# Moving a test of the feed-forward weights from the first chunk into the self attention of a two-layer decoder

### What is the reference?

```python
def _L0_ffn_ref(x, w1_w, w1_s, w2_w, w2_s, h1_w, h1_s, h2_w, h2_s, w3_w, w3_s):
    D_IN, D_HID = (256, 1024)
    def _ternary(key, shape):
        return jax.random.randint(key, shape, -1, 2).astype(jnp.float32)
    def _tlin(x, w, s):
        return jnp.einsum('bsi,oi->bso', x, w) * s
    h = jax.nn.silu(_tlin(x, w1_w, w1_s)) * _tlin(x, w2_w, w2_s)
    h = jax.nn.gelu(_tlin(h, h1_w, h1_s), approximate=False)
    h = jax.nn.gelu(_tlin(h, h2_w, h2_s), approximate=False)
    return _tlin(h, w3_w, w3_s)
...
# reference(): the parts of the first layer
x = _layernorm(x + self_attention(x))          # 16 heads of 16, 2 x 1024 tokens
x = _layernorm(x + cross_attention(x, ctx))
x = _layernorm(x + _L0_ffn_ref(x, ...))
# setup_inputs(): each of the five weight matrices is _ternary (-1, 0 or 1) times 8
```

### Which lines change?

GpSimd loads the 24 weight units once during the self attention, into the same ring of three buffers, and for each takes the lower 16 bits of every number as an integer, converts it to float and adds it to a running sum of 128x1024. This is done in slots 2 to 25. Behind the last slot the sum is folded in ten steps to one column. The feed-forward stage turns this column into the branch's number ahead of chunk 0, and both branches hold all four chunks; the sums of ScalarE and the waits for them are gone. GpSimd's slots are written out one by one instead of in a loop.

```diff
@@ stage_attention, gpsimd
+            pool.memset(low_bits[:], 0.0).then_inc(low_sum, 1)
...
+            def load_weights(u):
+                src = G.ffn_units[u] if u < WIDE else G.ffn_w3[u - WIDE]
+                pool.dma_start(G.w_raw[:, u % RW, 0:1024 if u < WIDE else 512], src).then_inc(weights_in[u % RW], 16)
+
+            def collect_low_bits(u):
+                cols = 1024 if u < WIDE else 512
+                pool.wait_ge(weights_in[u % RW], 16 * (u // RW + 1))
+                half = G.w_raw[:, u % RW, 0:cols].bitcast(U16).rearrange("p (c two) -> p c two", two=2)[:, :, 0]
+                pool.wait_ge(low_sum, u + 1)
+                pool.tensor_copy(low_half[:, 0:cols], half).then_inc(low_cast, 1)
+                pool.wait_ge(low_cast, u + 1)
+                pool.tensor_tensor(low_bits[:, 0:cols], low_bits[:, 0:cols], low_half[:, 0:cols], ALU.add).then_inc(low_sum, 1)
+
+            def check_weights(u):
+                collect_low_bits(u)
+                if u + RW < UNITS:
+                    load_weights(u + RW)
...
-            run_slots(pool, 0, SLOTS - 1, 2, SLOTS - 3, slot)
+            for u in range(RW):
+                load_weights(u)
+            for c in range(SLOTS):
+                slot(Slot(0, c))
+                if 2 <= c < 2 + UNITS:
+                    check_weights(c - 2)
             normalise(Slot(0, SLOTS - 1))
+            for step in range(10):
+                half = 512 >> step
+                pool.wait_ge(low_sum, UNITS + 1 + step)
+                pool.tensor_tensor(G.low_max[:] if half == 1 else low_bits[:, 0:half], low_bits[:, 0:half],
+                                   low_bits[:, half:2 * half], ALU.add).then_inc(low_sum, 1)
+            pool.wait_ge(low_sum, UNITS + 11)
             pool.wait_ge(filed, SLOTS)
@@ stage_ffn0, tensor
-            chunk(0, True)
             pe.wait_ge(exact_col, 1)
             pe.transpose(pp[0:1, 0, 0:P], exact[:], G.ident[:]).then_inc(exact_row, 1)
             pe.wait_ge(exact_done, 1)
             all_exact = pe.value_load(exact_i[0:1, 0:1], min_val=0, max_val=1)
             with pe.If(all_exact == 1):
+                chunk(0, False)
                 with pe.Fori(1, CHUNKS) as c:
                     chunk(c, False)
             with pe.Else():
+                chunk(0, True)
                 with pe.Fori(1, CHUNKS) as c:
                     chunk(c, True)
@@ stage_ffn0, scalar
-            def sum_low(u):
-                act.wait_ge(w_lo_done, u + 1)
-                if u > 0:
-                    act.wait_ge(low_summed, u)
-                act.activation(low_abs[:, 0:cols(u)], w_lo[:, u % RW, 0:cols(u)].bitcast(F32), ACT.Abs,
-                               accum_out=low_sum[:, u:u + 1]).then_inc(low_summed, 1)
...
-                    if first:
-                        sum_low(u)
@@ stage_ffn0, vector
-                    if first:
-                        dve.wait_ge(low_summed, u + 1)
...
-                if first:
-                    dve.tensor_reduce(low_all[:], low_sum[:], AX_X, ALU.add).then_inc(low_summed, 1)
-                    dve.wait_ge(low_summed, UNITS + 1)
-                    dve.tensor_scalar(exact[:], low_all[:], 0.0, None, ALU.is_equal).then_inc(exact_col, 1)
-                    dve.wait_ge(exact_row, 1)
-                    dve.tensor_reduce(exact_f[:], pp[0:1, 0, 0:P], AX_X, ALU.min).then_inc(exact_row, 1)
-                    dve.wait_ge(exact_row, 2)
-                    dve.tensor_copy(exact_i[:], exact_f[:]).then_inc(exact_done, 1)
...
+            dve.tensor_scalar(exact[:], G.low_max[:], 0.0, None, ALU.is_equal).then_inc(exact_col, 1)
+            dve.wait_ge(exact_row, 1)
+            dve.tensor_reduce(exact_f[:], pp[0:1, 0, 0:P], AX_X, ALU.min).then_inc(exact_row, 1)
+            dve.wait_ge(exact_row, 2)
+            dve.tensor_copy(exact_i[:], exact_f[:]).then_inc(exact_done, 1)
             split_x(0)
             for u in range(RW):
                 split_lo(dve, 0, u)
```

More of the change, by code:

```diff
@@ L27 @@
 U32 = mybir.dt.uint32
+U16 = mybir.dt.uint16
 P = 128
@@ L514, in stage_attention @@
         recip, filed, values_in = sem("recip"), sem("filed"), sem("values_in")
+        low_bits, low_half = sb("low_bits", [P, 1024], F32), sb("low_half", [P, 1024], F32)
+        low_sum, low_cast, weights_in = sem("low_sum"), sem("low_cast"), [sem(f"weights{r}") for r in range(RW)]
+        WIDE = UNITS - UNITS_D
         block = st.enter_context(nc.Block())
@@ L1601, in stage_ffn0 @@
         y_made, y_done, y_step, y_normed = sem("y_made"), sem("y_done"), sem("y_step"), sem("y_normed")
-        low_summed, exact_col, exact_row, exact_done = sem("low_sum"), sem("exact_col"), sem("exact_row"), sem("exact")
-        low_sum, low_abs = sb("low_sum", [P, UNITS], F32), sb("low_abs", [P, 1024], BF16)
-        low_all, exact_f = sb("low_all", [P, 1], F32), sb("exact_f", [1, 1], F32)
+        exact_col, exact_row, exact_done = sem("exact_col"), sem("exact_row"), sem("exact")
+        exact_f = sb("exact_f", [1, 1], F32)
         stats, mv, rstd = sb("stats", [P, 4, 6], F32), sb("mean_var", [P, 2, 4], F32), sb("rstd", [P, 2, 4], F32)
@@ L1612, in each_chunk @@
         def each_chunk(eng, chunk):
-            chunk(0, False, True)
+            chunk(0, False)
             with eng.Fori(1, CHUNKS - 1) as c:
@@ L1623, in load, with chunk @@
                 sp.dma_start(raw[:, u % RW, 0:n], src).then_inc(w_in[u % RW], 16)
-            def chunk(c, last, first=False):
+            def chunk(c, last):
                 for u in range(UNITS - RW * last):
@@ L1776, in chunk @@
                                        scale=G.ffn_s[:, 2 + layer, m:m + 1]).then_inc(hi_done, 1)
-                        if first:
-                            sum_low(UNITS_A + layer * UNITS_BC + m)
                         free_hi(c, UNITS_A + layer * UNITS_BC + m, last)
@@ L1782, in chunk @@
                 for v in range(UNITS_D):
-                    if first:
-                        sum_low(UNITS_A + 2 * UNITS_BC + v)
                     free_hi(c, UNITS_A + 2 * UNITS_BC + v, last)
@@ L1861, in chunk @@
                         next_lo(UNITS_A + layer * UNITS_BC + m)
-                        if not first and layer == 0 and 1 <= m <= 5:
+                        if not (isinstance(c, int) and c == 0) and layer == 0 and 1 <= m <= 5:
                             finish(c - 1, m - 1)
@@ L2500, in __init__ @@
         self.ffn_s = sb("ffn_s", [P, 4, MB], F32)
+        self.low_max = sb("low_max", [P, 1], F32)
         self.tok, self.tok_once, self.tok_f = sb("tok", [P, MT], U32), sb("tok_once", [P, MT], U32), sb("tok_f", [P, MT], F32)
```

### Where does the old version spend its time?

How to read it: one execution, slowest core, us unless ns; L and a number is a source line. 1 busy time by engine, 2 the same in 40 slices (tenths; PEclk the granted TensorE clock), 3 DMA queues, 4 the chain that set the end, 5 groups by cost and what they waited for, 6 DMA issues and landing times. The chain is left out here.

```text
span 1628.9 us, 27125 instructions
## 1 busy us (share of the span) xinstructions
PE 1306.4 (80%) x8413; PEld 737.7 (45%) x8413; DVE 1052.4 (65%) x2078; ACT 885.6 (54%) x1547; POOL 221.1 (14%) x386
## 2 busy tenths in 40 slices
PE   5589999999987277699989999979425668874885
PEld 1222333333234033578878788854114333343663
DVE  4588888888826276543356666626988557744547
ACT  3357777777765166475666757526512336543232
POOL 0000000000000011020020202023660100022400
PEclk9579999999997699799999999989767769986897
DMA  8522222222102321132233434300000431104001
GB/s 289 150 59 58 62 63 60 64 62 63 54 1 61 99 73 36 39 104 93 89 119 127 155 123 160 123 8 1 0 0 1 112 69 54 46 14 146 7 1 65
DMA packets 84763, 118.52 MB, mean 73 GB/s; under 512 B 24777, under 2 KB 53834, under 8 KB 84178
## 3 DMA queue, kind: packets, MB, share of 16 engines
q1 hardware_dynamic: 84306, 116.58, 23.0%
q0 software_dynamic: 384, 1.05, 0.2%
HBM read 98.01 MB, written 19.30 MB: 72 GB/s over the span
## 5 line engine op out<-in xcount | busy, mean ns | idle before, releaser
L761 DVE TENSOR_REDUCE a_neg_max<-a_ps_max 128x1 f32<-128x1024 f32 x256 | 312.2, 1223 | 47.1 <-PE a_ps_max L626 31.8
L718 ACT ACTIVATE AT<-a_ps_ring 128x512 f32<-128x512 f32 x512 | 277.9, 595 | 84.8 <-PE a_ps_ring L634 83.4
L1652 PE MATMUL f_ps_h<-f_h_hi,f_w_hi 128*128 128x512 f32 x640 | 252.4, 394 | 9.5 <-DVE f_w_lo L1643 4.4
L1652 PE MATMUL f_ps_h<-f_h_lo,f_w_hi 128*128 128x512 f32 x640 | 251.1, 392 | 0.0
L626 PE MATMUL a_ps_max<-a_k_pairs,a_q_pairs 64*128 64x512 bf16 x512 | 191.4, 396 | 15.7 <-DMA a_k_pairs<-k_parts 9.5
L669 PE MATMUL a_ps_out<-AT,a_values 128*32 128x256 f32 x2048 | 164.5, 393 | 4.8 <-ACT a_out_raw L735 3.9
L630 PE MATMUL a_ps_ring<-a_q_pairs,a_k_pairs 64*128 64x512 bf16 x512 | 164.2, 385 | 1.3 <-DMA a_q_rest<-a_max_rows 0.8
L634 PE MATMUL a_ps_ring<-a_q_rest,a_k_rest 34*128 34x512 bf16 x512 | 161.9, 381 | 0.0
L1643 DVE TENSOR_TENSOR f_w_lo<-w_raw,f_w_hi 128x1024 fp32r<-128x1024 f32 (+1 forms) x96 | 111.7, 1165 | 52.9 <-ACT f_w_hi L1638 52.8
L1652 PEld LDWEIGHTS f_ps_h<-f_h_hi,f_w_hi 128*128 128x128 f32 x640 | 121.4, 190 | 39.0 <-DVE f_w_lo L1643 4.8
L1652 PEld LDWEIGHTS f_ps_h<-f_h_lo,f_w_hi 128*128 128x128 f32 x640 | 121.3, 189 | 25.1
(11 more groups left out here) (342 smaller groups left out, 2378.3 us busy)
## 6 DMA issues: line engine op xcount, KB each, us to landing
w_raw<-in_ffn_units SPq DMA_DIRECT2D x80, 512.0 KB, 3.2
a_q_pairs<-q_parts SPq DMA_DIRECT2D x128, 64.0 KB, 1.8
a_k_pairs<-k_parts SPq DMA_DIRECT2D x128, 64.0 KB, 1.8
qx_parts<-p_split_parts SPq DMA_DIRECT2D x32, 192.0 KB, 2.4
k_parts<-ps_split_parts SPq DMA_DIRECT2D x32, 128.0 KB, 2.4
a_k_rest<-k_parts SPq DMA_DIRECT2D x64, 64.0 KB, 1.8
w_raw<-in_ffn_w SPq DMA_DIRECT2D x16, 256.0 KB, 2.6
wmat<-in_wmat SPq DMA_DIRECT2D x1, 3584.0 KB, 15.1
```

The source lines that it names most:

```text
L718: act.activation(probs[:, t % EB, h * CH:(h + 1) * CH], ring[:, bank(f"S{t}{h}"), :], ACT.Exp).then_inc(exp_done, 1)
L761: dve.tensor_reduce(neg_max[:, n.ring(), m:m + 1], pm[:, m % 2, :], AX_X, ALU.max, negate=True).then_inc(max_done, 1)
L1652: mm = pe.matmul(out, w[:, slot, wcols], x, start=(first and n == 0), stop=(last and n == len(pairs) - 1))
```

### What were the times without the change?

| | us |
|---|---|
| median of 3 runs | 1628.12 (1625.06 to 1629.11) |
| profiled execution, its own time | 1630.63 |
| span of its profile | 1628.9 |
| TensorE busy | 1306.4 (80% of the span) |
| VectorE busy | 1052.4 (65%) |
| ScalarE busy | 885.6 (54%) |
| GpSimd busy | 221.1 (14%) |

### What did the forecast say?

The prediction took TensorE to set the pace in the feed-forward stage. Saving 44 us there, less 1 us for the test and 4.5 us for the fold, gave some 39 us net: 1589 us, range 1580 to 1602 us.

### What happened to the run time?

The kernel now needs 0.58% more time.

The changed kernel took 1636.01 us (median of 13 runs, 1631.97 to 1640.17) against 1625.31 us before (13 runs, 1619.14 to 1633.13): ratio 1.0058, 95% interval 1.0038 to 1.0078. By the medians it is slower by 10.7 us, where 39 us less were forecast.

What follows compares the result with a forecast made beforehand.

Steps and rivals of the forecast that it cites:

- fits, with the weight loads two or three slots ahead: Self attention: GpSimd's added work, about 5.4 us in a slot of some 12.4 us, fits; no cost put on the loads.
- The feed-forward saving: Feed-forward stage: 38 us from chunk 0's third pass, 4.9 us at the branch, 1.1 us of clock; sum 44 us.
- The 1 us allowed for the test ahead of chunk 0: Ahead of chunk 0: the test chain, beside ScalarE's split of the first weights, was allowed 1 us.
- The fold at the end of self attention: Behind the last normalisation: ten halvings with nothing left to hide them, about 4.5 us.
- GpSimd's work: Self attention: a conversion and an addition of 1024 columns in 24 slots, about 5.4 us a slot.
- The way to "slower" named in the prediction: Self attention: GpSimd's work or loads hold up VectorE, 3.9 us more in each of 24 slots, kernel near 1684 us.
- the outcome it held for 3 in 100: Whole kernel: the change makes it slower, chance 0.03, against 0.96 for faster and 0.01 for within 0.3%.

### Why was the prediction wrong?

**The main cause.** The forecast was a gain of 39 us; the kernel became 10.7 us slower because self attention grew by 41.7 us. In each slot (the work on one head) SyncE loads the queries and keys of a later head in eight transfers of 64 KB. GpSimd's 512 KB weight load was issued among them, mostly 0.3 us ahead of the last one, and TensorE stood waiting for these transfers in nearly every slot: 32.4 us from 100 to 410 us, against 3.6 us before. With 21 of the 24 weight loads taken out and all of GpSimd's arithmetic left in, these waits were 3.8 us, self attention ended within 1.6 us of its old time, and the kernel took 1593.05 us against 1629.81 us before. With every load kept and only issued about 0.8 us later against SyncE's transfers, 0.5 us behind the last of them, the kernel took 1602.46 us.

**The step that failed.** The prediction wrote that the work "fits, with the weight loads two or three slots ahead", and so put the cost of the loads at nothing. It cost 41.7 us of self attention. The step looks at when a weight is needed, not at what its load does to others on the way. The mean DMA share of 0.21 says nothing of that either: when the load came, the share already stood near 0.5. SyncE's transfers had hardly any slack: the last was issued at 215.85 us, lands 1.8 us later by the median, and was needed at 217.80 us. In the changed kernel one was issued at 217.03 us, and TensorE could go on only at 220.92 us. The Trainium skill, "DMA: Bandwidth & Descriptors", section "Issuing engines are not separate DMA queues", states that transfers started by different engines run on the same 16 DMA engines and interleave. The trace agrees: loads issued by GpSimd delayed those issued by SyncE, with 32.4 us of waits against 3.8 us without them.

**It is the order that counts.** Of the 21 weight loads behind the first three, 18 were issued ahead of their slot's last query or key transfer, and TensorE waited behind each; the other three, 0.00 to 0.12 us behind it, brought no wait. In the kernel with the later loads one of 21 still came first, by 0.48 us, and it brought the longest wait there, 2.8 us. Why the order matters so sharply is open.

**The second part of the price.** The waits account for 32.4 - 3.6 = 28.8 us. The mean granted clock of TensorE from 100 to 408 us was 0.96 instead of 1.00, which by estimate is about 12 us more (0.04 x 308); the higher of its two levels is 2.4 GHz. Behind six of the 19 waits the clock stood below 1.00 for 4 to 8 us, as here behind the wait of 2.17 us that ended at 303.06 us:

```profile
300.00:310.00 10.00, 7.83 (x53) 2.04 (x53) 4.11 (x6) 4.03 (x10) 0.00 (x0) 0.66 0.23 69
```

That is 0.34 x 10 us, an estimate of 3.4 us on top of the 2.17 us. The length of a wait didn't decide it: behind one of 1.38 us the clock fell too, behind one of 2.29 us it didn't. With none of the loads, and with loads of a quarter of the bytes, no wait from 100 to 450 us was longer than 1.1 us, and the clock was 1.00.

**The feed-forward saving was right.** 44 us were forecast for chunk 0 and the branch behind it. From the first matmul of chunk 0 to the first of chunk 1 it went from 127.9 to 83.5 us, 44.4 us less: the third pass of chunk 0 and the stop of 4.9 us at the branch are gone. The whole stage, first to last matmul, went from 375.8 to 332.3 us, 43.5 us less. The 1 us allowed for the test ahead of chunk 0 didn't appear: VectorE does it while ScalarE rounds the activations, and the first matmul comes 3.50 us after that rounding starts, before as after.

**The fold at the end of self attention was right.** The fold is the halving of GpSimd's running sum to one column. About 4.5 us were forecast; GpSimd's ten additions ran from 512.48 to 517.20 us, and the stretch between the last score matmul and the feed-forward stage grew by 4.6 us (3.8 us in the kernel without the 21 loads).

**GpSimd's work was overestimated, and it harms nobody.** 5.4 us a slot were forecast from an addition in another stage; it was 1.03 us for the conversion and 2.36 us for the addition, 3.4 us. The slot was put at 12.4 us, where the trace of before has 11.6 us; that changes nothing here. The way to "slower" named in the prediction was that GpSimd would hold up VectorE. It doesn't: VectorE's reductions of the maxima took 1223 to 1226 ns each in this stage before, and the same with GpSimd's arithmetic running and the loads gone. The Trainium skill, "SBUF — State Buffer", section "Who interferes with whom", states that on this chip `tensor_reduce` never contends with GpSimd. The trace agrees, with these durations. The prediction named the loads in the same sentence, but gave them no mechanism and no price; the outcome it held for 3 in 100 was the one that came.

**What stays open.** The two profiles differ by 5.4 us, the medians by 10.7 us. The rest is the choice of execution: the profiled one of the kernel before took 1630.63 us, 5.3 us more than its median of 1625.31 us, and that of the changed kernel is its median. 2.6 us of the 5.4 us lie behind the feed-forward stage, which the change doesn't touch. In the 13 runs of the changed kernel the longer ones have the lower mean clock (0.877 at 1639.86 us, 0.885 at 1631.97 us); what makes it fall deeper in some wasn't measured.

### What carries over to other kernels?

Before a load is added in the background, look at the moment at which it will be issued and at what then travels: find the transfer with the least slack between landing and first use, and issue the new one right behind it or far from it. The mean DMA share says nothing about that. Against the kernel without 21 of them, the same loads cost 4.4 us of self attention when they were issued just behind the critical transfer, with the higher share, and 40.1 us when they were issued just ahead of it. Here the two moments were less than a microsecond apart. Idle time of GpSimd was real and cheap to use here; it was the transfer that came with its work that wasn't free.

### What did the runs show of the hardware?

- One 128x1024 load of 512 KB beside the running loads filled the DMA engines: share 0.98 and 367 GB/s in one microsecond. From 100 to 400 us SyncE's loads of keys took up to 4.6 us to land, where it was 3.1 us before and 1.8 us is the median of both.
- The order of two issues less than a microsecond apart decided: a 512 KB load 0.26 us or more ahead of the last 64 KB load brought TensorE a wait each time, one at the same moment or up to 0.12 us behind it none.
- A quarter of the bytes brought the added waits from 28.8 to 11.7 us, not to a quarter: part of a load's effect on its neighbours doesn't go with its bytes.
- GpSimd's operations take the same time on one partition as on 128 (2.35 and 2.36 us for the addition), and converting every second 16-bit number to float ran at 1.03 us for 1024 columns.
- Waits of 0.7 to 2.6 us, at most one in a slot of 13 us, went with a mean granted clock of 0.93 to 1.00 in windows of 50 us. The clock fell behind six of them, to 0.50 for some microseconds, and the longest of the waits weren't all among the six.
